# Output by channel, table 0 stored by channel group, and taps summed in PSUM, in a fused deformable-convolution and gated-convolution kernel

**Trace summary.** The page is one execution under the profiler, slowest core; times in us unless marked ns, Lnnn a source line. Parts: engine busy times, 40 slices in busy tenths (PEclk is TensorE's granted clock), DMA queues, the critical chain, the costliest instruction groups (busy, mean ns, idle before and its releaser), DMA issues. The chain is left out here.

```text
span 13554.2 us, 196573 instructions
## 1 busy us (share of the span) xinstructions
PE 9868.6 (73%) x53635; PEld 5842.8 (43%) x53635; DVE 9867.5 (73%) x9058; ACT 2459.6 (18%) x5377; POOL 9802.3 (72%) x10323
## 2 busy tenths in 40 slices
PE   5666666666777777777777777777777676777779
PEld 3333333333444444444444444444444444444457
DVE  6666666666777777777777777777777777777765
ACT  2111111111111111111111111111111111111124
POOL 5777777777777777777777777777777777777740
PEclk8888788888888888888888888888888888888889
DMA  6444444444444444444444444444444444444421
GB/s 208 139 141 139 140 140 142 142 136 132 134 134 132 134 133 134 133 134 132 132 133 134 133 134 132 135 131 136 131 122 121 123 121 122 121 123 122 122 79 44
DMA packets 1082879, 1765.40 MB, mean 130 GB/s; under 512 B 449616, under 2 KB 724400, under 8 KB 1082160
## 3 DMA queue, kind: packets, MB, share of 16 engines
q0 software_dynamic: 495744, 1356.47, 33.4%
q1 hardware_dynamic: 504880, 337.08, 8.9%
q10 hardware_dynamic: 81664, 66.54, 1.5%
HBM read 1569.15 MB, written 190.05 MB: 130 GB/s over the span
## 5 line engine op out<-in xcount | busy, mean ns | idle before, releaser
L648 POOL DMA_INDIRECT b_room<-table,b_idx x10272 | 9758.4, 950 | 3172.5 <-issue 3158.3
L894 PE MATMUL b_pcv<-b_room,held_wf 128*64 128x380 f32 (+1 forms) x28416 | 4503.3, 478 | 0.0
L1182 DVE TENSOR_TENSOR b_room<-b_room,b_pwt 128x4608 f32<-128x4608 f32 x576 | 2826.4, 4907 | 1310.9 <-DMA b_room<-table,b_idx 1240.8
L894 PEld LDWEIGHTS b_pcv<-b_room,held_wf 128*64 128x64 f32 x28416 | 2004.3, 137 | 2474.4 <-issue 2473.7
L1195 DVE TENSOR_REDUCE b_samp<-b_room 128x1152 f32<-128x4608 f32 x288 | 2344.7, 8141 | 40.9 <-DVE b_room L1182 11.0
L1195 DVE TENSOR_REDUCE b_spare<-b_room 128x1152 f32<-128x4608 f32 x288 | 2339.9, 8125 | 38.0 <-DVE b_room L1188 4.7
L669 ACT ACTIVATE b_room<-b_ptr 128x384 f32<-128x384 f32 x1728 | 809.9, 490 | 8225.8 <-PE b_ptr L878 8177.2
L878 PE MATMUL b_ptr<-held_ident,b_samp 128*128 128x128 f32 x2592 | 502.7, 335 | 1875.2 <-DVE b_samp L1195 1802.7
L878 PE MATMUL b_ptr<-held_ident,b_spare 128*128 128x128 f32 x2592 | 525.5, 347 | 1639.7 <-DVE b_spare L1195 1594.4
L878 PEld LDWEIGHTS b_ptr<-held_ident,b_samp 128*128 128x128 f32 x2592 | 346.7, 168 | 2056.1 <-issue 1862.6
L888 PE MATMUL b_pcv<-b_room,held_wf 128*128 128x380 f32 (+2 forms) x3552 | 1206.6, 496 | 18.4 <-issue 13.8
(11 more groups left out here) (137 smaller groups left out, 5894.8 us busy)
## 6 DMA issues: line engine op xcount, KB each, us to landing
b_spare<-table SPq DMA_DIRECT2D x12288, 1.0 KB
b_room<-table,b_idx POOLq DMA_INDIRECT x10272
b_ywin<-y_t SPq DMA_DIRECT2D x96, 576.0 KB, 5.3
table<-b_yp SPq DMA_DIRECT2D x576, 96.0 KB
b_side<-x_t SPq DMA_DIRECT2D x281, 192.0 KB, 3.9
b_xres<-x_t SPq DMA_DIRECT2D x192, 192.0 KB
x_t<-b_x SPq DMA_DIRECT2D x192, 192.0 KB, 2.1
b_xx<-x_t SPq DMA_DIRECT2D x144, 192.0 KB
```

Source lines behind the costliest of these rows:

```text
L648: pool.indirect_dma_start(out=corners[q][:, t, :], out_offset=None, in_=rows, in_offset=bass.IndirectOffsetOnAxis(ap=idx[g][:, q, t:t + 1] ...
L894: mm = pe.matmul(dst[h * CG:(h + 1) * CG, :, cols], held.wf[:, g, 4 * h + j, 3 * dy + dx, :], src, start=False, stop=a == len(order) - 1 a ...
L1182: mix = dve.tensor_tensor(v, v, bc(weights[:, 0:by_gather, :].rearrange("p t k -> p (t k)").unsqueeze(2), [P, 4 * by_gather, CG]), ALU.mult)
```

**Timings so far.**

- median of 3 runs (lowest, highest): 13563.7 us (13555.93, 13569.39)
- profiled execution, its own time and span: 13555.9 us, 13554.2 us
- busy: PE, DVE, ACT, POOL: 9868.6, 9867.5, 2459.6, 9802.3 us
- gathers, L648 on POOL: x10272, busy 9758.4 us, mean 950 ns; idle before them 3172.5 us, of which 3158.3 us "issue"
- DVE waiting for gathered data, L1182: 1240.8 us
- POOL waiting for the indices, L1162: 0.6 us
- last stage: DVE busy in the last 454 us: 247.8 us
- one of the 25 steps of the first stage, undisturbed: 2.59 us
- the same around the bias sums, L1115 to L1112: 5.93 us (54.19 to 60.12)
- activation table load, L742, in the first norm: 1.28 us
- first store of table 0 issued, first gather: 49.45 us, 139.87 us

**Computes.**

```python
# layer 0: x + L0(gn(x))
x = conv1x1(x, w_init, b_init)
for g in range(4):                        # channel groups of 64
    xi = x[..., g * 64:(g + 1) * 64]
    offsets = conv3x3(xi, w_off[g], b_off[g])
    sampled = bilinear(xi, offsets)       # 9 points per pixel, 4 corners each
    h = depthwise3x3(sampled, w_dw[g], b_dw[g])
    outs.append(conv1x1(h, w_pw[g], b_pw[g]))
# layer 1: x + L1(gn(x))
xz = x_flat @ W_in.T                      # 256 -> 2 * 512
x_branch, z_branch = split(xz, 2)
u = silu(causal_conv4(x_branch, conv_w) + conv_b)
out = (4 * u * silu(z_branch)) @ W_out.T  # the four scans add up to 4 * u
```

**Patch.**

1. The output is [256, 4 * 9216], by channel, and is transposed outside the kernel. The output projections take W_out as the stationary operand and the pixels as the moving one. In the main loop the residual is still added by TensorE with an identity; in the last stage VectorE adds it as it evicts PSUM, and ScalarE's copy is gone.
2. Table 0: the four quarters are interleaved over the partitions (partition x * 4 + a), and a row's four stores are one per channel group, each from all 128 partitions, where they were one per quarter, each from 32.
3. The sums of the conv taps in the main loop are kept in the PSUM bank of the output (two at a time), and VectorE computes the next indices between taps (0, 1) and taps (2, 3).
4. The bias sums come first on TensorE, and an early Sqrt loads ScalarE's table.

```diff
-        by_step = whole.rearrange("p c (a r x j) -> p r c j a x", a=QUARTERS, r=QROWS, j=XRUN)
+        by_step = whole.rearrange("p c (a r x j) -> p r c j x a", a=QUARTERS, r=QROWS, j=XRUN)
...
+        def tap_sum(m):
+            return po[:, m % 2 * 256:m % 2 * 256 + CHUNK]
...
             def store_pairs(r):
                 sp.wait_ge(s_near, STEPROWS - r)
-                if r == QROWS - 1:
-                    sp.wait_ge(s_edge, 1)
-                else:
+                if r < QROWS - 1:
                     sp.wait_ge(s_above, QROWS - 1 - r)
-                for a in range(QUARTERS):
-                    part = slice(a * XGROUPS, (a + 1) * XGROUPS)
-                    row = a * QROWS + r
-                    dst = (tables[0][W:, :].rearrange("(g n) c -> g n c", g=GROUPS)[:, row * W:(row + 1) * W, :]
-                           .rearrange("g (x j) c -> x g (j c)", j=XRUN))
-                    src = pairs[slot_of(r)][part].rearrange("p g j h c -> p g (j h c)")
+                for g in range(GROUPS):
+                    dst = (tables[0][W:, :].rearrange("(g a r x j) c -> g r x a (j c)", g=GROUPS, a=QUARTERS, r=QROWS,
+                                                      j=XRUN)[g, r])
+                    src = pairs[slot_of(r)][:, g, :, :, :].rearrange("p j h c -> p (j h c)")
                     sp.dma_start(dst, src).then_inc(s_pair_out[slot_of(r)], 16)
...
             def output(c, row):
-                act.activation(ob[0:W, :, :], po[0:W, :].rearrange("p (q c) -> p q c", q=CROWS), ACT.Copy
+                act.activation(ob, po[:, 0:CT * CHUNK].rearrange("p (c n) -> p c n", c=CT), ACT.Copy
                                ).then_inc(s_ob, 1)
                 act.wait_ge(s_ob, START + c + 1)
-                act.dma_start(out_rows[:, ds(row, CROWS), :], ob[0:W, :, :]).then_inc(s_out, 16)
+                act.dma_start(out_cols[:, :, ds(row * W, CHUNK)], ob).then_inc(s_out, 16)
             act.wait_ge(s_eps, 1)
+            act.activation(std[:, NORMS * CT - 1:], held.eps[:], ACT.Sqrt, bias=held.eps[:, 0:1])
...
-                            act.wait_ge(s_u, START + MT * c + m + 1)
-                            act.activation(u[:, m, :], u[:, m, :], ACT.Silu, bias=held.cb[:, m:m + 1]
+                            act.wait_ge(s_u, START + MT * c + m // 2 * 2 + 2)
+                            act.wait_ge(s_ops, START + c)
+                            act.activation(u[:, m, :], tap_sum(m), ACT.Silu, bias=held.cb[:, m:m + 1]
...
             def project(a, c, after):
-                for q in range(CROWS):
-                    dst = po[0:W, q * C:(q + 1) * C]
+                for c in range(CT):
+                    dst = po[:, c * CHUNK:(c + 1) * CHUNK]
                     for m in range(MT):
-                        pe.matmul(dst, u[:, m, q * W:(q + 1) * W], held.wo[:, m, :], start=m == 0, stop=False,
+                        pe.matmul(dst, held.wo[:, m, c * P:(c + 1) * P], u[:, m, :], start=m == 0, stop=False,
                                   skip_group_check=True)
-                    for k in range(CT):
-                        mm = pe.matmul(dst[:, k * P:(k + 1) * P], xr[:, k, q * W:(q + 1) * W], held.ident[:],
-                                       start=False, stop=True, skip_group_check=True)
+                    mm = pe.matmul(dst, held.ident[:], xr[:, c, :], start=False, stop=True, skip_group_check=True)
...
+            biases()
             pe.wait_ge(s_const, 16 * len(CONSTS))
...
-                if i == 3:
-                    biases()
...
             def taps(c, ms):
...
-                            dve.wait_ge(s_ops, START + c)
-                            dve.tensor_scalar(u[:, m, :], src, held.cw[:, m, j:j + 1], None, ALU.mult
+                            if m < 2:
+                                dve.wait_ge(s_ob, START + c)
+                            else:
+                                dve.wait_ge(s_us, START + MT * c + 2)
+                            dve.tensor_scalar(tap_sum(m), src, held.cw[:, m, j:j + 1], None, ALU.mult
...
-                            dve.scalar_tensor_tensor(out=u[:, m, :], in0=src, scalar=held.cw[:, m, j:j + 1],
-                                                     in1=u[:, m, :], op0=ALU.mult, op1=ALU.add
+                            dve.scalar_tensor_tensor(out=tap_sum(m), in0=src, scalar=held.cw[:, m, j:j + 1],
+                                                     in1=tap_sum(m), op0=ALU.mult, op1=ALU.add
...
                     if before:
+                        if after:
+                            dve.wait_ge(s_yp, START + a + 1)
                         taps(c, (0, 1))
+                    indices(n + 1, g)
+                    if g:
+                        next_block(n + 1)
+                    if before:
                         taps(c, (2, 3))
                         dve.wait_ge(s_u, START + MT * (c + 1))
                         dve.tensor_copy(xb[:, :, 0:HALO], xb[:, :, CHUNK:CHUNK + HALO]).then_inc(s_hal, 1)
                         gate(c)
-                    indices(n + 1, g)
-                    if g:
-                        next_block(n + 1)
```

In the last stage (POOL's loads of `xin` wait for the new add instead of for the projection):

```diff
-                for k in range(PT):
-                    dst = pso[:, k // 2, (k % 2) * C:(k % 2 + 1) * C]
+                for c in range(CT):
                     for m in range(MT):
-                        pe.matmul(dst, yb[s][:, m, k * P:(k + 1) * P], held.wo[:, m, :], start=m == 0, stop=False,
-                                  skip_group_check=True)
-                    for c in range(CT):
-                        mm = pe.matmul(dst[:, c * P:(c + 1) * P], xin[j][:, c, k * P:(k + 1) * P], held.ident[:],
-                                       start=False, stop=True, skip_group_check=True)
+                        mm = pe.matmul(pso[:, c, 0:BLK], held.wo[:, m, c * P:(c + 1) * P], yb[s][:, m, :],
+                                       start=m == 0, stop=m == MT - 1)
...
+            def add_residual(t, q, j):
+                s = j % 2
+                dve.wait_ge(s_ops, START + t + 1)
+                dve.wait_ge(s_out[s], START + 16 * (2 * q + j // 2))
+                dve.tensor_tensor(ob[s][:], pso[:, :, 0:BLK], xin[j][:], ALU.add).then_inc(s_ob, 1)
```

More of the change, by code:

```diff
@@ L178, in phase_main @@
     x1_rows = x1_t.rearrange("c p b n -> p c b n")
-    out_rows = out.rearrange("b h w c -> w (b h) c")
+    out_cols = out.rearrange("(c p) n -> p c n", p=P)
     sems = []
@@ L223, in phase_main @@
         xb, u, sz = (part.rearrange("p (m n) -> p m n", m=MT) for part in parts[2:5])
-        ob = parts[5].rearrange("p (q c) -> p q c", q=CROWS)
+        ob = parts[5][:, 0:CT * CHUNK].rearrange("p (c n) -> p c n", c=CT)
         ahead_y = parts[5][:, 0:CT * CHUNK].rearrange("p (c n) -> p c n", c=CT)
@@ L616, in _ @@
                 if stores_before(r - 1):
-                    pool.wait_ge(s_pair_out[slot_of(r - 1)], 16 * QUARTERS * stores_before(r - 1))
+                    pool.wait_ge(s_pair_out[slot_of(r - 1)], 16 * GROUPS * stores_before(r - 1))
                 pool.tensor_copy(pairs[slot_of(r - 1)][:, :, :, 1, :].rearrange("p g j c -> p (g j) c"),
@@ L625, in _ @@
             for k in range(SLOTS_PAIR):
-                pool.wait_ge(s_pair_out[k], 16 * QUARTERS * QROWS // SLOTS_PAIR)
+                pool.wait_ge(s_pair_out[k], 16 * GROUPS * QROWS // SLOTS_PAIR)
             pool.sem_inc(s_gate, 1)
@@ L704, in nat_out @@
                 if k > 0:
-                    act.wait_ge(s_pair_out[SLOTS_PAIR - k], 16 * QUARTERS * QROWS // SLOTS_PAIR)
+                    act.wait_ge(s_pair_out[SLOTS_PAIR - k], 16 * GROUPS * QROWS // SLOTS_PAIR)
                     act.wait_ge(s_above, QROWS - SLOTS_PAIR + k)
@@ L716, in step_in @@
             def step_in(i):
+                if i == 0:
+                    act.wait_ge(s_edge, 1)
                 if i > 1:
@@ L721, in step_in @@
                 for c in range(CT):
-                    dst = xs[i % 2][:, c, :].rearrange("p (j a x) -> p j a x", j=XRUN, a=QUARTERS)
+                    dst = xs[i % 2][:, c, :].rearrange("p (j x a) -> p j x a", j=XRUN, a=QUARTERS)
                     if r < QROWS:
@@ L725, in step_in @@
                     else:
-                        dst, src = dst[:, :, 0:QUARTERS - 1, :], by_step[:, 0, c, :, 1:QUARTERS, :]
+                        dst, src = dst[:, :, :, 0:QUARTERS - 1], by_step[:, 0, c, :, :, 1:QUARTERS]
                     a = act.activation(dst, src, ACT.Identity, bias=held.coefs[:, 1, c:c + 1],
@@ L962, in group_sums @@
                 pe.wait_ge(s_sums0, number)
-                pe.matmul(bank[:, 0:2 * CT], held.gavg[:], moments[:, of, :].rearrange("p c k -> p (c k)"),
+                pe.matmul(bank[:, 2 * CT:4 * CT], held.gavg[:], moments[:, of, :].rearrange("p c k -> p (c k)"),
                           start=True, stop=True, skip_group_check=True).then_inc(s_gsum0, 1)
@@ L978, in step_product @@
             def step_product(i):
-                n = P if i else P - XGROUPS
                 pe.wait_ge(s_xs, i + 1)
```

(51 more changed lines are left out.)

**After the run.** Change in run time: -0.56%.

The changed kernel takes 13,489.15 us (median of 4 runs, 13,485.34 to 13,492.0) where the kernel before takes 13,566.55 us on the same chip (4 runs, 13,555.93 to 13,570.81). In a later series of runs on another chip the same kernel took 13,479.84 us beside 13,555.2 us: 0.9944 again, [0.9927, 0.9961], 75 us less.

What follows compares the result with a forecast made beforehand. The prediction took GpSimd's 10,272 back-to-back gathers to bound the main loop. Gains of 32 us (last stage), 18 us (start) and 10 us (main loop) made 60 us: 13,563.7 - 60 = 13,504 us, range 13,465 to 13,534.

Steps and rivals of the forecast that it cites:

- the three places: Whole kernel: gains must come before the first gather, after the last one, or from a faster gather.
- Last stage, forecast 32 us: Last image on TensorE: output projection falls from 3,840 to 3,072 columns, 1.36 us in each of 24 blocks, 32 us less.
- Main loop, forecast 10 us: Main loop gathers: if VectorE's taps disturb GpSimd, sums in PSUM return part of 0.005 us per gather, counted as 10 us.
- an upper bound of 38 us: Main loop: gathers take 1.2535 us without taps, 1.2584 us with them; 0.005 us in 7,700 gathers, 38 us in all.
- Earlier indices, forecast nothing: Main loop: earlier indices bring nothing, as GpSimd waits for them for under 1 us in all.
- the new waits between taps, ScalarE and TensorE: Main loop: these waits cost nothing on the path, because VectorE idles for a quarter of the time.
- First stage, forecast 18 us: Before the first gather: 13 us from faster stores plus 5 us from bias sums and early activation table, together 18 us.
- the stores 13 us: Start, table stores: reading all 128 partitions instead of 32 should drain them faster, counted as 13 us.
- a row slightly wrong: Start: last table stores still being issued until 134.2 us, read as over 11 us behind the last eviction.
- the 5 us given to the bias sums and the table load: Start: bias sums out of the steps and the early activation table give 5 us more.
- new destinations which jump between quarters: Table 0 stores, strongest way to a slower kernel: jumps per 1,536 bytes double 90 us of storing, about 13,615 us; slower 0.02.

**Why the prediction was right, and which terms were mis-sized.**

The forecast was 13,504 us (13,465 to 13,534), 60 us less than the 13,563.7 us known then. Measured were 77 us less, 13,489 beside 13,567 us, and 75 us less on a second chip, 13,479.8 beside 13,555.2 us. The direction and the three places were right. The outcome has two causes of about the same size, with a third one behind them: 768 columns per block less on TensorE in the last stage (33 us); VectorE's tap operations, which had held up GpSimd's gathers while both inputs and the result lay in SBUF and no longer do so with the sums in PSUM (about 30 us with the order of the indices that belongs to it); and a faster store of table 0 (6 to 7 us). That the sum came within 17 us is in part luck: the loop's gain was put 20 us too low and the first stage's about 10 us too high, and the two errors partly cancel.

**Last stage, forecast 32 us: right in mechanism and size.** TensorE had no gap there, and the output projection went from 3,840 to 3,072 columns. A block went from 16.84 to 15.48 us and the stage from 416.2 to 381.9 us. With the residual put back on TensorE alone, all else as changed, a block took 16.77 us, the stage 415.5 us and the kernel 13,512.6 us, 32.8 us more. Turning the operands, the wider evictions and ScalarE's freed time gave less than 1 us of stage time together. The add on VectorE takes 0.96 us per block and nobody on the path waits for it.

**Main loop, forecast 10 us: right in the suspicion, a third of the size.** GpSimd issues its gathers without a break, so that the time of one gather counts. The forecast took the difference between images without and with taps as an upper bound of 38 us, counted a quarter of it without a reason for the quarter, and left open how VectorE could disturb GpSimd. With the sums put back in SBUF alone the kernel took 13,509.4 us, 30 us more than the 13,479.8 us of the changed one, and with the sums moved to PSUM alone the kernel before took 23.4 us less. A gather's issue under the old tap operations took 0.9936 us and without them 0.9464; under the new ones it takes 0.9467. A count of the gathers that VectorE's taps overlap would have given the size: they cover 543 us of issue time in the kernel before, which at 0.047 us more for each 0.95 us covered is an estimate of 27 us. The Trainium skill, "SBUF — State Buffer", section "Who interferes with whom", says that a VectorE instruction with two inputs in SBUF contends with a GpSimd instruction that reads SBUF. The trace agrees, for a gather that takes its row numbers from SBUF. The 0.047 us are a mean: a gather at whose start such a tap runs (from 0.1 us before it to at least 0.135 us after it) ends 0.82 us after the tap's end, as if it were held until then. There are 320 such gathers in the kernel before, all 320 are held, and they take 1.01 us on average; a gather that is not held takes its 0.946 us.

**Earlier indices, forecast nothing: wrong.** The forecast looked only for GpSimd waiting for indices, under 1 us in all, and that was true. The step that failed was the statement next to it, that the new waits between taps, ScalarE and TensorE cost nothing because VectorE idles for a quarter of the time. With the indices behind the gate again, VectorE waited 157.8 us in 144 places for ScalarE between the two pairs of taps, GpSimd waited 30 times instead of 5 for a corner buffer, and the kernel took 8.3 us more (13,488.1 beside 13,479.8 us). Average idle time was no slack here, where VectorE hands back GpSimd's corner buffers just in time.

**First stage, forecast 18 us: about half of it came.** The first gather left at 130.2 us instead of 139.9. The forecast gave the stores 13 us, a number that it did not work out; of these 7 came: with the stores by quarters back, the first gather stood at 137.4 us and the kernel at 13,486.0 us, 6.2 us more. It also read a row slightly wrong: the last stores' issue ended 10.6 us behind the last eviction (134.24 and 123.69 us), and not over 11. The rest of the old delay was not the stores' shape, since 9.9 us still lie between the last eviction and the first gather. Of the 5 us given to the bias sums and the table load, 0.5 to 2.5 came: with the old stores the first gather left at 137.4 us with these two edits, and without them at 139.9 us in one profile and at 137.9 us in another (the kernel before with nothing but its sums in PSUM). In the changed kernel the bias sums stand in the chain of the first norm: the group mean reaches VectorE at 37.13 us instead of 33.26, the coefficients are there 2.5 us later even with the 1.28 us table load gone (38.24 and 35.72 us), and what the undisturbed steps give back afterwards leaves 1.4 us by the fifth eviction (58.68 and 60.12 us). The old cost of 3.3 us in the steps was real; most of it was moved, not removed. That new destinations which jump between quarters would double the storing time did not happen.

The terms add up to 32.8 (last stage) + 29.6 (sums in PSUM, with the indices between the pairs) + 6.2 (stores) = 68.6 of 75.4 us. The bias sums and the table load account for one or two of the rest; the others are within the spread of executions.

**What to carry to other kernels.**

Where GpSimd issues gathers back to back, count the VectorE operations with two tensor inputs in SBUF that run beside it, and the tensor_scalar operations from SBUF to SBUF. Move one of the two inputs of the first, or the result of the second, to PSUM: here 1,728 of the first and 576 of the second cost over 20 us although no wait shows it. Look at the longest gathers and not only at their mean, which hid holds of up to 0.29 us. A buffer with room for half of the work brings a wait between the halves; put independent work of the same engine there, even where that engine idles on average. In a stage that TensorE fills without gaps, a residual added by an identity costs its columns, and VectorE or ScalarE can add it as it evicts.

**What the runs showed of the hardware that was not expected.**

- Some VectorE operations hold a gather until they end, and others do not touch it. The table has the gathers with a VectorE operation running from 0.1 us before their start to at least 0.135 us after it (how many of them took over 0.955 us, and the mean of all of them in us):

```
VectorE operation, tensor inputs -> result       kernel before          changed kernel
later taps (see below)                           320 of 320, 1.014      3 of 284, 0.947
first tap (see below)                            53 of 53, 0.988        0 of 77, 0.946
gate product, 2 in SBUF -> SBUF                  64 of 64, 1.021        42 of 42, 1.022
difference for weights, 2 in SBUF -> SBUF        64 of 64, 0.982        33 of 33, 0.982
weighting, 1 in SBUF and 1 in PSUM -> SBUF       4 of 2,182, 0.945      8 of 2,163, 0.946
reduction, 1 in SBUF -> SBUF                     8 of 3,583, 0.945      20 of 3,588, 0.946
```

  Where all of a row are over 0.955 us, they end 0.81 to 0.83 us after the operation's end, but for a few that a second operation seems to hold once more. The scattered few in the other rows stay below 0.965 us. The later taps have two inputs in SBUF and the result there in the kernel before, and one input and the result in PSUM in the changed one; the first tap has one input in SBUF, and its result went from SBUF to PSUM.
- For the operations with two tensor inputs it is the second input in SBUF that counts and not the result. The weighting writes to SBUF and does not hold a gather. The last products of the corner weights have both inputs in SBUF and their result in PSUM, and where they alone covered a gather's first 0.13 us in the changed kernel, all 19 gathers were held.
- The first tap shows another case. The same section of the Trainium skill's "SBUF — State Buffer" has tensor_scalar among the operations that can take both shared ports and then block GpSimd. The trace agrees: with input and result in SBUF it held 53 of 53 gathers, with the result in PSUM none of 77. It goes the other way too: 75 first taps of the kernel before that began 0.48 to 0.70 us after a gather's start ran 0.443 us on average instead of the usual 0.320, and ended on average 1.027 us after that start.
- A first tap became slower when its output moved from SBUF to PSUM (mean 341 to 418 ns, median 320 to 421 ns), while the scalar_tensor_tensor stayed (411 and 415 ns).
- The gate products and the index arithmetic keep their inputs in SBUF: the changed kernel still has 188 gathers over 0.965 us, 16.0 us in all. That is about what a further step of this kind could gain, an estimate that no run tested.
- Executions of one kernel differ by some 10 us in the undisturbed gather: in image 0, which has no taps, it took 0.9461 to 0.9464 us in five profiles and 0.9469 to 0.9472 in four, over 10,272 gathers, and the image ran 3,212.2 to 3,213.0 us or 3,214.3 to 3,215.6 us. Both occurred on two chips, and the cause is open. A difference of 10 us between single profiles is therefore no verdict; medians of runs side by side on one chip were needed to see the 8 us of the indices.
